# The condition term of groups 2 to 7 as a masked plane instead of a matmul

### Which function is being tuned?

```python
row_zero = v.sum(-1) == 0
q_exp = where(row_zero[..., None], 0.0, q[:, None, :])        # the condition, masked by token
self_feat = concatenate([v, q_exp], -1) @ W_self.T + b_self
output = self_feat
for d in range(2):
    A = (adj if d == 0 else swapaxes(adj, 1, 2))[:, :, :20, :]
    cond, vb = A.sum(-1), A @ w_bias + b_bias                 # the edge's count and bias
    # 16 heads of 32: queries from all tokens, keys and values from the first 20
    aff = where(cond > 0, q @ k / sqrt(32), -9e15) + vb
    output = output + softmax(aff) @ values + bout
return v + relu(output)
```

### What was edited?

For groups 2 to 7 the fourth matmul is gone. The condition's projection is turned once by VectorE in the opening (so that features lie on partitions), a mask of nonzero rows is made in place of the one-hot, ScalarE writes a plane of mask x condition + bias in pieces of 108 columns, sixteen a group, and VectorE adds the plane to the chunk from PSUM. The sum is rounded by ScalarE from SBUF in one instruction of 512 columns a chunk; VectorE makes the low parts of the first two chunks, GpSimd of the last two (GpSimd's low part of the first 20 tokens alone is gone there). GpSimd also adds the mask of the edges to their bias, which VectorE did, and some of VectorE's edge work stands elsewhere in its order. The opening's second row-sum matmul waits for the turn.

```diff
@@ self_features (TensorE)
-                three_pass(..., close=False)
-                if o == 0:
-                    pe.wait_ge(onehot_done, g + 1)
-                nc.tensor.matmul(ps, cvec[:, cols], onehot[:, 0:REST], start=False, stop=True).then_inc(sf_mm, 1)
+                mm = three_pass(..., close=(g >= 2))
+                if g < 2:
+                    if o == 0:
+                        pe.wait_ge(onehot_done, g + 1)
+                    mm = nc.tensor.matmul(ps, cvec[:, cols], onehot[:, 0:REST], start=False, stop=True)
+                mm.then_inc(sf_mm, 1)
@@ queries (TensorE)
+                    elif o == 0 and c < 2:
+                        pe.wait_ge(sf_split, 2 * FC + (g - 2) * 2 + c + 1)
+                    elif o == 0:
+                        pe.wait_ge(sf_lowered, (g - 2) * 2 + c - 1)
@@ ScalarE
+            def spread_plane(g, b):
+                act.wait_ge(masked, g - 1)
+                act.wait_ge(cvec_turned, 4)
+                ...
+                for o in range(FC):
+                    nc.scalar.activation(plane[:, o, b, :], x_sum[:, b * R:(b + 1) * R], ACT.Identity,
+                                         bias=bself_c[:, o:o + 1], scale=cvec_b[:, o, g * GB + b:g * GB + b + 1]
+                                         ).then_inc(planed, 1)
+            def round_kept(g, o):
+                act.wait_ge(sf_summed, (g - 2) * FC + o + 1)
+                act.wait_ge(kv_filled, g + 3)
+                nc.scalar.activation(sf_hi[:, o], sf[g % 2][:, o], ACT.Copy).then_inc(sf_rounded, 1)
@@ ScalarE, group n >= 2
-                round_self(n, 0); fill_kv(n); keep_self(n, 0); self_out(n, 1); self_out(n, 2)
-                round_self(n, 3); exponent(g, 0); keep_self(n, 3)
+                fill_kv(n)
+                for o in range(FC):
+                    round_kept(n, o)
+                exponent(g, 0)
@@ VectorE
+            def mask(g):
+                dve.wait_ge(rows_full, (g - 1) * 16)
+                nc.vector.tensor_scalar(x_sum[:], x_sum[:], 0.0, None, ALU.not_equal).then_inc(masked, 1)
+            def sum_self(g, o):
+                dve.wait_ge(sf_mm, g * FC + o + 1)
+                dve.wait_ge(planed, (g - 1) * FC * GB)
+                if o == 0:
+                    dve.wait_ge(result_done, (g - 1) * GB)
+                nc.vector.tensor_tensor(sf[g % 2][:, o, :, M:N], <the chunk in PSUM>, plane[:, o], ALU.add
+                                        ).then_inc(sf_summed, 1)
+            nc.vector.transpose(cond_turned[:]..., bank[7]).then_inc(turned, 1)      # opening
+            for k in range(4):                                                       # opening
+                nc.vector.tensor_copy(cvec_b[rows], cond_turned[rows, :, k, :]).then_inc(cvec_turned, 1)
@@ VectorE, group n >= 2
-                self_low(n, 0); turn_scores(g, 1); top(g, 0); self_low(n, 1); top(g, 1)
-                self_low(n, 2); self_low(n, 3)
+                sum_self(n, 0); turn_scores(g, 1); top(g, 0); sum_self(n, 1); top(g, 1)
+                low(n, 0); sum_self(n, 2); sum_self(n, 3); low(n, 1)
@@ GpSimd
+            def edge_add(g, k):
+                pool.wait_ge(adj_step, (g * 2 + k + 1) * 5)
+                nc.gpsimd.tensor_tensor(comb_c[k][:], comb_c[k][:], count[k][:], ALU.add).then_inc(comb_done, 1)
+            def low(g, o):
+                pool.wait_ge(sf_rounded, g * FC + o + 1)
+                nc.gpsimd.tensor_tensor(sf_lo[:, o], sf[g % 2][:, o], sf_hi[:, o].bitcast(F32), ALU.subtract
+                                        ).then_inc(sf_lowered, 1)
@@ GpSimd, group n >= 2
-                kv_low(n)
                 shift(g, 0)
                 shift(g, 1)
+                low(n, 2)
+                low(n, 3)
```

More of the change, by code:

```diff
@@ L43, in cond_gat_kernel @@
         sf_kv = sb("sf_kv", [P, FC, KT])
-        cvec = sb("cvec", [P, F], F32R)
-        onehot = sb("onehot", [P, KT], F32R)
+        cvec_b = sb("cvec_b", [P, FC, B])
         ones = sb("ones", [P, P])
@@ L52, in cond_gat_kernel @@
         x_hi, x_lo = sb("x_hi", [P, FC, REST], F32R), sb("x_lo", [P, FC, REST], F32R)
-        x_pair = sb("x_pair", [P, 2 * KH])
         x_sum = sb("x_sum", [P, REST])
@@ L56, in cond_gat_kernel @@
         adj_a = sb("adj_a", [P, NB * M, L], I32)
-        count = sb("count", [P, NB * M])
+        count = [sb(f"count{k}", [P, NB * M]) for k in range(2)]
         comb_c = [sb(f"comb_c{k}", [P, NB * M]) for k in range(2)]
+        with ExitStack() as first:
+            cond_turned = sb("cond_turned", [P, FC, FC, B], F32, first)
         comb = [sb(f"comb{k}", [P, GB, NB * M]) for k in range(2)]
         t_red = [sb(f"t_red{k}", [P, HP * NB]) for k in range(3)]
+        with ExitStack() as first:
+            cvec = sb("cvec", [P, F], F32R, first)
+            onehot = sb("onehot", [P, KT], F32R, first)
+            x_pair = sb("x_pair", [P, 2 * KH], F32, first)
+        plane = sb("plane", [P, FC, GB, R + 4])[:, :, :, 0:R]
         with ExitStack() as first:
@@ L108, in cond_gat_kernel @@
         ones_ready = sem("ones_ready")
+        turned, cvec_turned, masked, planed, sf_summed, sf_lowered = (
+            sem("turned"), sem("cvec_turned"), sem("masked"), sem("planed"), sem("sf_summed"), sem("sf_lowered"))
         tok_full, rows_summed, rows_stored, rows_full = sem("tok_full"), sem("rows_summed"), sem("rows_stored"), sem("rows_full")
@@ L205, in main_freed @@
                 return sf_added, PARTS + o + 1
+            if kind == "self" and g < 2:
+                return sf_split, g * FC + o + 1
             if kind == "self":
-                return sf_split, g * FC + o + 1
+                return sf_summed, (g - 2) * FC + o + 1
             return q_kept, g * HP + o + 1
@@ L223, in part_red @@
             b, f = part_of(k)
-            whole = t_red[(G * GB - 2) % 3] if b == 2 else count
+            whole = t_red[(G * GB - 2) % 3] if b == 2 else count[0]
             return whole[:, f * HP // 2 * NB:(f + 1) * HP // 2 * NB]
@@ L281, in spread_sums @@
                 else:
-                    sp.wait_ge(onehot_done, g)
+                    sp.wait_ge(planed, (g - 2) * FC * GB)
                 sp.dma_start(x_sum[:], sum_dram.rearrange("r b -> (r b)").partition_broadcast(P)
@@ L487, in kv_sums @@
                     pe.wait_ge(cond_split, 1)
+                    pe.wait_ge(turned, 1)
                 nc.tensor.matmul(bank[6 + h][:, 0:KH], ones[:], x_pair[:, 0:KH], start=True, stop=True
@@ L538, in fresh @@
                     pe.wait_ge(*main_freed(old))
-                    if old[0] == "self":
+                    if old[0] == "self" and old[1] < 2:
                         pe.wait_ge(sf_kept, old[1] * FC + old[2] + 1)
@@ L557, in self_features @@
                     pe.wait_ge(x_split, (g + 1) * 2)
-                three_pass(ps, lambda c: wv_hi[:, o, c, :], lambda c: wv_lo[:, o, c, :],
-                           lambda c: x_hi[:, c, :], lambda c: x_lo[:, c, :], close=False)
-                if o == 0:
-                    pe.wait_ge(onehot_done, g + 1)
-                nc.tensor.matmul(ps, cvec[:, cols], onehot[:, 0:REST], start=False, stop=True).then_inc(sf_mm, 1)
+                mm = three_pass(ps, lambda c: wv_hi[:, o, c, :], lambda c: wv_lo[:, o, c, :],
+                                lambda c: x_hi[:, c, :], lambda c: x_lo[:, c, :], close=(g >= 2))
+                if g < 2:
[3 more added lines that the diff above has]
+                mm.then_inc(sf_mm, 1)
             def queries(g, o):
@@ L571, in feature_ready @@
                         pe.wait_ge(w_split, split_index(WQ + o // FC * FC) + c + 1)
-                    if o == 0:
+                    if o == 0 and g < 2:
                         pe.wait_ge(sf_split, g * FC + c + 1)
-                if o == 0:
+                    elif o == 0 and c < 2:
+                        pe.wait_ge(sf_split, 2 * FC + (g - 2) * 2 + c + 1)
+                    elif o == 0:
+                        pe.wait_ge(sf_lowered, (g - 2) * 2 + c - 1)
+                if o == 0 and g < 2:
                     pe.wait_ge(kv_lowered, g + 1)
@@ L762, in fill_kv @@
                 nc.scalar.activation(sf[g % 2][:, :, :, 0:M], src, ACT.Copy).then_inc(kv_filled, 1)
-                nc.scalar.activation(sf_hi[:, :, :, 0:M], src, ACT.Copy).then_inc(kv_filled, 1)
+                if g < 2:
+                    nc.scalar.activation(sf_hi[:, :, :, 0:M], src, ACT.Copy).then_inc(kv_filled, 1)
+            def spread_plane(g, b):
+                act.wait_ge(masked, g - 1)
+                act.wait_ge(cvec_turned, 4)
+                if g == 2:
+                    act.wait_ge(sf_mm, 2 * FC)
+                else:
+                    act.wait_ge(sf_summed, (g - 2) * FC)
+                for o in range(FC):
[6 more added lines that the diff above has]
+                nc.scalar.activation(sf_hi[:, o], sf[g % 2][:, o], ACT.Copy).then_inc(sf_rounded, 1)
             def round_self(g, o):
@@ L853, in _ @@
                 n = g + 1
```

(87 more changed lines are left out.)

### What does the profiler show before the change?

One profiled execution on the slowest core, in us unless ns is written; L12 is line 12 of the kernel. 1 busy time (PEld: TensorE's weight loads), 2 busy tenths in 40 slices (PEclk: granted clock), 3 DMA queues, 4 the chain that ended last, 5 costly groups with the idle time before them and its releaser, 6 DMA issues.

```text
span 409.7 us, 11252 instructions
## 1 busy us (share of the span) xinstructions
PE 396.4 (97%) x4802; PEld 338.1 (83%) x4802; DVE 290.5 (71%) x402; ACT 202.0 (49%) x352; POOL 246.7 (60%) x191
## 2 busy tenths in 40 slices
PE   7999999999999999999999999999999999999953
PEld 6799998898888878878977888788888887899942
DVE  3585428317117798869886977897798878886895
ACT  5439293443446355535554455546464633544430
POOL 5352019220306784776677677676685778585994
PEclk9999999999999999999999999999999999999995
DMA  7870196542356024552563268245824640250142
GB/s 245 284 271 2 51 347 171 155 154 98 91 135 161 2 70 128 168 176 75 152 185 132 78 192 219 55 139 143 231 82 128 138 137 27 72 161 2 54 155 104
DMA packets 38705, 55.02 MB, mean 134 GB/s; under 512 B 9712, under 2 KB 23280, under 8 KB 38008
## 3 DMA queue, kind: packets, MB, share of 16 engines
q1 hardware_dynamic: 38656, 54.31, 44.8%
HBM read 41.96 MB, written 11.02 MB: 129 GB/s over the span
## 4 chain that ended last, share of the span: by engine, by line
PE 88%; POOL 5%; issue 2%; DVE 1%; DMA 1%; SPq 1%; ACT 0%; POOLq 0%
PE psum L447 26%; PE psum L449 25%; PE psum L448 25%; PE psum L599 6%; PE psum L619 3%; PE psum L562 2%; DMA stage<-in_WvO_dram 1%; POOL s L1280 1%; PE psum L508 1%; POOL x_res L1251 1%; POOL s L1272 1%; POOL w L1289 1%; POOL x_more L1251 1%; POOL w L1311 0%; SPq L339 0%
## 5 line engine op out<-in xcount | busy, mean ns | idle before, releaser
L447 PE MATMUL psum<-sf_hi,wq_hi 128*128 128x512 f32 (+1 forms) x288 | 108.4, 376 | 0.0
L449 PE MATMUL psum<-sf_hi,wq_lo 128*128 128x512 f32 (+1 forms) x288 | 105.5, 366 | 0.0
L448 PE MATMUL psum<-sf_lo,wq_hi 128*128 128x512 f32 (+1 forms) x288 | 105.3, 366 | 0.0
L795 ACT ACTIVATE qT<-psum,bq_c 128x512 f32<-128x512 f32 (+1 forms) x72 | 46.2, 642 | 95.7 <-PE psum L449 95.7
L1272 POOL TENSOR_TENSOR s<-s,comb 128x640 f32<-128x640 f32 x30 | 46.7, 1559 | 34.7 <-DVE s L1013 34.6
L447 PEld LDWEIGHTS psum<-sf_hi,wq_hi 128*128 128x128 f32 x288 | 54.2, 188 | 13.0 <-issue 4.6
L449 PEld LDWEIGHTS psum<-sf_hi,wq_lo 128*128 128x128 f32 x288 | 54.3, 189 | 9.2
L448 PEld LDWEIGHTS psum<-sf_lo,wq_hi 128*128 128x128 f32 x288 | 54.3, 189 | 8.4 <-issue 0.2
L1228 POOL TENSOR_TENSOR x_lo<-x_raw,x_hi 128x864 fp32r<-128x864 f32 x16 | 33.1, 2071 | 44.5 <-ACT x_hi L745 44.5
L1289 POOL TENSOR_TENSOR w<-s,t_red 128x640 f32<-128x640 f32 x30 | 38.3, 1278 | 26.9 <-DVE t_red L1029 26.6
L1013 DVE STREAM_TRANSPOSE s<-psum 128x1024 f32<-128x1024 f32 x30 | 36.8, 1228 | 17.9 <-PE psum L599 16.6
(11 more groups left out here) (122 smaller groups left out, 782.1 us busy)
## 6 DMA issues: line engine op xcount, KB each, us to landing
x_raw<-in_xrT_dram SPq DMA_DIRECT2D x16, 432.0 KB, 4.3
x_tok<-in_xrow_dram SPq DMA_DIRECT2D x6, 864.0 KB
x_res<-in_xT_dram SPq DMA_DIRECT2D x16, 256.0 KB, 6.6
out_dram<-x_res SPq DMA_DIRECT2D x16, 256.0 KB, 2.2
x_more<-in_xT_dram SPq DMA_DIRECT2D x14, 256.0 KB, 6.5
out_dram<-x_more SPq DMA_DIRECT2D x14, 256.0 KB, 7.3
adj_a<-in_adj_dram SPq DMA_DIRECT2D x8, 440.0 KB, 4.0
adj_b<-in_adj_dram SPq DMA_DIRECT2D x8, 440.0 KB, 4.1
```

Source lines behind the costliest of these rows:

```text
L447: nc.tensor.matmul(ps, a_hi(c), b_hi(c), start=(c == 0), stop=False)
L448: nc.tensor.matmul(ps, a_hi(c), b_lo(c), start=False, stop=False)
L449: mm = nc.tensor.matmul(ps, a_lo(c), b_hi(c), start=False, stop=(close and c == FC - 1))
L795: nc.scalar.activation(qT[:, hp, toks], main_bank(("query", g, o))[:, 0:toks.stop - toks.start], ACT.Identity, bias=bq_c[:, hp:hp + 1]).th ...
```

### How fast was the old version?

| what | before |
|---|---|
| measured time | 410.66 us (409.73 to 410.96) |
| profiled execution, its own time | 411.5 us |
| its span | 409.7 us |
| TensorE matmul busy | 396.4 us (97%) |
| TensorE weight load busy | 338.1 us (83%) |
| VectorE busy | 290.5 us (71%) |
| GpSimd busy | 246.7 us (60%) |
| ScalarE busy | 202.0 us (49%) |

### Faster or slower?

Run time went down by 0.59%.

The changed kernel takes 408.21 us (median of 20 executions, 407.36 to 412.18) where the kernel before takes 410.72 us (409.65 to 412.55). The ratio is 0.9941, 95% interval 0.9923 to 0.996: 2.5 us faster, where 24 removed matmuls of 0.20 us should give 4.8 us. The traced execution is one of the slower ones, 411.08 us, so its span is nearly that of before.

The account below looks back on a forecast made before the run. The prediction took TensorE to bound the kernel, with 88% of the chain of waits. From 410.66 us it subtracted 4.8 us for removed matmuls and added 0.4 us, giving 406.3 us, range 405.0 to 408.6 us.

Parts of the forecast that it names:

- its slot of 0.20 us: TensorE, self features of groups 2 to 7: mask matmul starts 242.46, successor 242.66; 24 removed take 4.8 us off.
- 0.4 us of opening and late chunks: Allowance added to the time: the opening's turn and four copies, plus an occasional late chunk, 0.4 us together.
- about 1.1 us to spare: Last chunk to first query reading it: 3.9 us available, 2.8 us needed by VectorE, ScalarE, GpSimd; no regular wait expected.
- The strongest way to the other side: GpSimd's last low part 1.8 us later, TensorE stands 0.7 us in six groups, opening 2 us: 412.1 us; slower 0.06.
- the sketch: Estimated path from finished chunk to low part: VectorE addition 0.67, ScalarE rounding 0.67, GpSimd subtraction 1.4 us: 2.8 us.
- The work on the other engines is free: ScalarE's sixteen plane pieces a group fall between query evictions; VectorE loses a mark and an edge step; no regular wait.

### Why was the prediction right in direction and half the gain missing?

The forecast was 406.3 us within 405.0 to 408.6; the time is 408.21 us, faster as forecast and inside the range, near its upper end. A second measurement of the same kernel gave 408.81 us, just above it. That the range held is luck in part: nothing in its working stood for the wait that took most of the missing gain.

- **A removed matmul is worth its slot of 0.20 us, not its recorded 0.36 us; 24 give 4.8 us.** Right. From one group's self features to the next, undisturbed, took 310.35 - 271.69 = 38.66 us before, and 309.20 - 271.36 = 37.84 us in the changed kernel with the edge load moved later: 0.82 us a group, 4.9 us in six.
- **Nothing else ends up on the chain but 0.4 us of opening and late chunks.** This is the step that failed: the term was mis-sized. Two waits came on. The larger is the main cause of the missing gain: TensorE pauses inside the second block of scores, the 128 small matmuls right ahead of a group's queries, 2.94 us in all in the traced execution of the change and 4.12 us in a second one, against 0.62 us before. The prediction looked at the engines that feed the queries, and did not ask what TensorE would run into when it gets to the score block earlier. That block is reached by three removed matmuls, about 0.6 us, sooner within the group, and in group 4 the edge load (440 KB for a later group), issued 4.4 us ahead of it before, is issued 3.4 us ahead now. The result store (256 KB) queued behind that load then reaches into the block. Cutting that store to one partition took every pause away (406.21 us); cutting the load took away those of groups 1 to 5 (406.09 us); moving the load behind the store in the queue, with nothing left out, took every one away (405.82 us). Removing the matmuls from the old kernel alone brought the pauses (2.45 us); putting matmuls back into the new one took most of them away (0.39 us). The 0.4 us for the opening itself were not seen: in a traced execution of the new opening without the fall of the clock the first self features started at 83.40 us, before at 83.69 us.
- **VectorE, ScalarE and GpSimd deliver the last chunk's low part 2.8 us after the chunk, with about 1.1 us to spare.** In time in groups 2 to 6, where no trace shows the queries waiting for it, but with less to spare. The single durations were well put (VectorE's addition 0.6 us for 0.67, ScalarE's rounding 0.63 us for 0.67, GpSimd's subtraction 1.4 us for 1.4). Left out was that GpSimd makes two of them one after the other, behind its shifts, and does not get there sooner when TensorE does: counted from the group's first block of scores, its second low part ended after 12.7 us with the matmuls put back as without them (with the edge load moved later). The query that reads it came 0.9 us behind that end with the matmuls, and 0.3 us behind it without. In the last group that was too little. Its queries go over 256 columns instead of 512, and TensorE comes to the fourth chunk in half the time; the margin was read from a group of 512. TensorE stood there until 364.79 us for GpSimd's result of 364.74, and the stretch to the next attention grew by 1.1 us. VectorE making the fourth low part there brought that stretch from 12.8 to 12.1 us.
- **The strongest way to the other side was GpSimd late by 0.7 us in each of six groups, 412.1 us.** GpSimd was late against the sketch, by 0.8 us where 1.8 were supposed (3.6 us after the chunk, with the edge load moved later), and it reached TensorE in one group only.
- **The work on the other engines is free.** Right within the noise: with as many matmuls as before but all the new work, the kernel took 410.59 us against 410.82, ratio 1.0009 (0.9987 to 1.0031).

By the traces, slots, pauses and last group sum to -4.9 + 2.3 (2.94 - 0.62) + 1.1 = -1.5 us; the medians differ by -2.5 us, and with the edge load later, where the same terms give -4.9 - 0.6 + 1.1 = -4.4, by -5.0. The two traced executions of before and after show two more terms. The opening was 2.4 us longer after, which comes and goes. And from the last block of scores to the end the kernel before took 409.7 - 375.88 = 33.8 us, the changed one 409.3 - 376.49 = 32.8 us, though VectorE's last instruction ends 30.5 us behind that block in both; the 1.0 us lies behind it, where only the last result stores are left, which the change does not touch. With these the sum is -0.1 us, and the spans differ by -0.4. Whether the longer end is the rule for the kernel before, which would account for the 1 us in the medians, one trace of it cannot show.

The Trainium skill says on the page DMA: Bandwidth & Descriptors, section Queues, rings and completion order, that each DMA engine takes a ring's descriptors in order. The runs agree with that: issued 2.3 to 2.4 us ahead of the block, the store was all but over at the block's start when the 440 KB load was not ahead of it, and ran until 2.5 us behind it when it was.

### What carries over to other kernels?

Time taken off the bounding engine moves it against the transfers, whose times other engines set: before counting the gain, look at which stores and loads will be under way when that engine reaches its densest instructions, and at the order of the queue. Here one load moved in that order was worth about as much as the change had gained: 405.82 us against 408.2 to 408.8. When two results come from the same engine, its margin is that of the second. And a margin read from a steady group has to be read again in the last one, if its work is cut into smaller pieces.

### What did the runs show that was not expected?

TensorE can stop inside a block of 128 small matmuls and their 128 weight loads, where it waits for no semaphore, for 0.1 to 1.3 us a block. All pauses but one stood in blocks that a store of 256 KB to DRAM, queued behind a load of 440 KB, had reached, and most such blocks had one (not the one at 207.28 us). In most the first pause began 1.2 to 1.6 us after the block's start, behind about 100 or more of the matmuls, and in several only after the store's last packet (with the matmuls put back, 1.1 us after it). The load with the store cut did not do it (406.21 us, no pause), nor the spread of the sums, nor the stores of group 6, which have no such load ahead. The one exception is a pause of 0.57 us in group 0 with only loads under way. Through what path transfers stop TensorE stays open.

Two candidates can be named, and no run here tells them apart. One is TensorE's code: the page of after lists the instruction transfers:

```profile
q8 instruction: 37, 0.61, 0.6%
```

The Trainium skill, page Runtime: NRT & Kernel Launch, section Instruction fetch mechanics, says that an engine's code comes in blocks of 16 KiB over a queue of its own; 0.61 MB in 37 packets, each of 16 KiB in the trace, agrees. But in the change's two traces the packets of that queue began from 1.8 us before to 2.3 us after the start of the paused blocks, in no fixed relation to the pauses; and in the block that paused with the matmuls put back, from 321.80 to 323.98 us, none was under way: one ended at 317.65 us, the next began at 327.25 us. So a code transfer under way is not needed for a pause. The other is the recording of the trace: the Trainium skill, page NOTIFIC — the notification-queue block, section Overflow: three behaviours, one of which stalls the engine, says that the block that writes an engine's records to memory can hold the engine up when its internal queue is full. No run here shows that, nor whether an execution without records pauses.
